# Applying a layer norm on ScalarE by pairs of batches instead of on VectorE batch by batch

**Profile.** One profiled execution on the slowest core, in us unless ns is written; L12 is line 12 of the kernel. 1 busy time (PEld: TensorE's weight loads), 2 busy tenths in 40 slices (PEclk: granted clock), 3 DMA queues, 4 the chain that ended last, 5 costly groups with the idle time before them and its releaser, 6 DMA issues.

```text
span 571.7 us, 10376 instructions
## 1 busy us (share of the span) xinstructions
PE 471.6 (82%) x3178; PEld 359.4 (63%) x3178; DVE 318.8 (56%) x1031; ACT 154.0 (27%) x397; POOL 313.8 (55%) x369
## 2 busy tenths in 40 slices
PE   3999989984959999999979999999578767667291
PEld 1656744454628889888978767577346656556181
DVE  4549679978803343434333478877784534435162
ACT  5332040003304334333332311256142322222000
POOL 7995730022067777777776515644006777777141
PEclk9999899987879999999998999999779999998597
DMA  8990010171466889888886294001164886674791
GB/s 290 354 384 27 1 55 0 32 250 57 109 192 184 259 257 254 264 239 275 261 269 211 87 292 152 0 1 54 29 167 137 258 248 194 221 210 128 225 351 49
DMA packets 61047, 100.46 MB, mean 176 GB/s; under 512 B 9968, under 2 KB 41680, under 8 KB 60880
## 3 DMA queue, kind: packets, MB, share of 16 engines
q1 hardware_dynamic: 50512, 71.42, 40.7%
q0 software_dynamic: 10496, 28.56, 16.4%
HBM read 75.49 MB, written 24.46 MB: 175 GB/s over the span
## 4 chain that ended last, share of the span: by engine, by line
PE 42%; DVE 17%; POOL 13%; issue 10%; DMA 9%; SPq 3%; ACT 3%; DVEq 0%; POOLq 0%; ACTq 0%
PE bank L1100 10%; PE bank L1108 9%; POOL e_y_rows L1059 6%; POOL arena L1053 5%; DMA arena<-e_y_rows 4%; DVE arena L679 3%; DVE acc L670 3%; PE bank L324 3%; SPq L1205 3%; PE bank L1089 3%; DMA arena<-token_rows,arena 3%; DMA e_y_rows<-arena 2%; PE bank L1488 2%; POOL arena L596 2%; PE bank L1030 2%
## 5 line engine op out<-in xcount | busy, mean ns | idle before, releaser
L1053 POOL DMA_INDIRECT arena<-token_rows,arena x104 | 101.0, 971 | 86.3 <-issue 29.9
L1059 POOL DMA_INDIRECT e_y_rows<-arena x104 | 102.8, 989 | 36.0 <-issue 28.5
L1100 PE MATMUL bank<-arena 128*88 128x128 f32 (+1 forms) x832 | 112.8, 279 | 0.4 <-ACT arena L1132 0.3
L1100 PEld LDWEIGHTS bank<-arena 128*88 128x88 f32 (+1 forms) x832 | 100.6, 164 | 1.3 <-ACT arena L1132 1.1
L1108 PE MATMUL bank<-arena 88*128 88x256 f32 (+1 forms) x336 | 92.5, 389 | 3.2 <-DVE arena L1183 3.0
L1132 ACT ACTIVATE arena<-bank 128x256 f32<-128x256 f32 x104 | 39.9, 384 | 133.6 <-PE bank L1089 133.4
L1089 PE MATMUL bank<-ident,arena 128*128 128x128 f32 x208 | 42.3, 288 | 33.7 <-DMA arena<-token_rows,arena 33.5
L1182 DVE TENSOR_TENSOR arena<-arena 128x1 int32<-128x1 f32 x104 | 16.8, 162 | 93.6 <-PE bank L1108 74.9
L1108 PEld LDWEIGHTS bank<-arena 88*128 88x128 f32 (+1 forms) x336 | 57.1, 195 | 7.6 <-issue 3.2
L1089 PEld LDWEIGHTS bank<-ident,arena 128*128 128x128 f32 x208 | 28.9, 148 | 49.2 <-DMA arena<-token_rows,arena 21.7
L204 POOL TENSOR_SCALAR veps<-mv 128x1 f32<-128x1 f32 x36 | 12.7, 352 | 83.1 <-DVE mv L199 82.8
(11 more groups left out here) (236 smaller groups left out, 745.4 us busy)
## 6 DMA issues: line engine op xcount, KB each, us to landing
arena<-in_up_dram SPq DMA_DIRECT2D x32, 352.0 KB
arena<-in_down_dram SPq DMA_DIRECT2D x32, 352.0 KB
e_y_rows<-acc SPq DMA_DIRECT2D x7, 1024.0 KB, 10.3
arena<-e_y_rows SPq DMA_DIRECT2D x8, 896.0 KB, 11.1
arena<-e_y_rows SPq DMA_DIRECT2D x8, 768.0 KB, 10.1
arena<-in_up_dram SPq DMA_DIRECT2D x16, 384.0 KB, 3.5
arena<-in_down_dram SPq DMA_DIRECT2D x16, 192.0 KB, 3.7
arena<-in_filters_dram SPq DMA_DIRECT2D x1, 2048.0 KB, 12.4
```

The costliest lines, as they stand in the source:

```text
L1053: pool.indirect_dma_start(out=m.xg[:, x % m.span, :], out_offset=None, in_=rows, in_offset=bass.IndirectOffsetOnAxis(ap=m.list[:, x:x + 1] ...
L1059: pool.indirect_dma_start(out=m.y_rows, out_offset=bass.IndirectOffsetOnAxis(ap=m.home[:, x % SLOTS:x % SLOTS + 1], axis=0), in_=m.y[:, x ...
L1100: mm = pe.matmul(bank[2 + x % 2][0:m.im, i * P:(i + 1) * P], m.ring_up[:, x % SLOTS, c0:c0 + m.im], m.xgT[:, x % 2, d, :], start=(d == 0), ...
```

**Starting point.**

- time, median of 3 runs: 571.11 us (570.99 to 575.03)
- profiled execution: 573.61 us, its span 571.7 us
- TensorE matmul busy: 471.6 us (82%)
- VectorE busy: 318.8 us (56%)
- GpSimd busy: 313.8 us (55%)
- ScalarE busy: 154.0 us (27%)
- mean granted TensorE clock: 0.935

**Reference program.**

```python
def _layernorm(x, axis=-1, eps=1e-05):
    m = jnp.mean(x, axis=axis, keepdims=True)
    v = jnp.var(x, axis=axis, keepdims=True)
    return (x - m) / jnp.sqrt(v + eps)

# x, ctx_2048: (8, 128, 256) float32
x = _layernorm(x + _L0_attn_ref(x, ...), axis=-1)
x = _layernorm(x + _L0_xattn_ref(ctx_2048, ctx_2048, x, L0_xattn_ssm_kernel, L0_xattn_D, 8), axis=-1)   # the second norm
x = _layernorm(x + _L0_ffn_ref(x, L0_ffn_gate_w, ...), axis=-1)   # 64 experts, top 6, and a shared expert
# then retention, cross attention and 32 experts (top 8), each with its norm
```

**Patch.** ScalarE applies the second norm to batches 0 to 5 from PSUM, as `x * rstd + shift`. GpSimd makes `rstd` and `shift = -mean * rstd` for batches 0 and 1, 2 and 3, 4 and 5 together, and `rstd` alone for batches 6 and 7. VectorE applies the last two. Statistics, transposes and halves stay; ScalarE's high halves of pairs 0 and 1 come behind its batches 3 and 5.

```diff
@@ stage2_act
-            for p in range(4):
+            for b in range(6):
+                act.wait_ge(done.rstd, n2.rstd + b // 2 * 2 + 2)
+                act.activation(X[:, b, :], bank[2 + b % 4][:, 0:D], ACT.Identity, scale=rstd[:, b:b + 1], bias=shift[:, b:b + 1]
+                               ).then_inc(done.x, 1)
+                if b >= 3 and b % 2:
+                    norm_hi(act, n2, b // 2 - 1)
+            act.wait_ge(before_in, 16)
+            act.activation(before[:, :], before_f[:, :], ACT.Copy).then_inc(tables3_half, 1)
+            for p in range(2, 4):
                 norm_hi(act, n2, p)
-                if p == 1:
-                    act.wait_ge(before_in, 16)
-                    act.activation(before[:, :], before_f[:, :], ACT.Copy).then_inc(tables3_half, 1)
@@ stage2_dve
                 if b < B:
                     dve.wait_ge(conv_turned, b + 1)
                     norm_stats(dve, chain, n2, b, bank[2 + b % 4][:, 0:D])
-                if b >= 1:
+                if b == 7:
+                    dve.wait_ge(done.x, n2.x + 6)
+                if b >= 7:
                     norm_apply(dve, n2, b - 1, bank[2 + (b - 1) % 4][:, 0:D])
                 if b >= 4 and b % 2 == 0:
                     norm_lo(dve, n2, b // 2 - 2)
@@ stage2_pool
-            for b in range(B):
-                norm_rstd(pool, chain, n2, b)
+            norm_rstds(pool, chain, n2)
```

**Estimate beforehand.** No engine is full; the bound is the dependent chain through VectorE's statistics of batch 7, started 3.3 us later by two stalls: 571.1 + 3.3 = 574.4 us. Predicted 574.3 us, range 572.4 to 576.2.

**Effect.** The edit cost 0.71% of the run time.

Over ten runs of each, the kernel went from a median of 573.22 us (570.99 to 575.65) to 577.16 us (573.92 to 580.06). The ratio is 1.0071 with a 95% interval of 1.0051 to 1.0091: slower by 3.9 us, between 2.9 and 5.2.

The account below looks back on a forecast made before the run.

Parts of the forecast that it names:

- The sum of the stage: Second norm, before routing: VectorE stalls twice at low halves, so statistics of batch 7 start near 135.45 us, 3.3 us later.
- the first stall: VectorE's low half of pair 0, behind batch 4's statistics: batch 5's statistics start at 130.75 us instead of 129.43.
- The second stall: VectorE's low half of pair 1, between statistics of batches 6 and 7: the latter start near 135.45 us instead of 132.14.
- The way to the end: From the last logits through routing to the kernel's end: nearly all of the 3.3 us comes out.
- The rival: Pair latency hides behind TensorE's products, VectorE keeps its shed 3.1 us: about 568 us; faster by over 1% given 0.02.
- TensorE's longer gaps: TensorE idles longer between its work; this may cost some tenths of a us more.

**Why the prediction had the mechanism right and the time too low.**

- **The main cause.** The change made the kernel 3.9 us slower (573.2 to 577.2) because it made VectorE wait, in its own queue, for a high half that ScalarE was keeping back. ScalarE wrote the high half of pair 1 only behind the applications of batches 4 and 5, and these started 1.8 us after the second aggregate, when GpSimd had made root and shift. VectorE, with the low half of pair 1 between the statistics of batches 6 and 7, stood for 2.43 us. With nothing altered but the place of ScalarE's high halves, straight behind their own pair, the kernel took 573.4 us against 572.9 before (ratio 1.0007, 0.9983 to 1.0032), where the change has 1.0071 (1.0051 to 1.0091). With VectorE's low halves put one batch later instead, it took 574.4 us (ratio 1.0027, 1.0000 to 1.0053).
- **Two queues, each in its order.** "PSUM — Partial Sum Buffer" of the Trainium skill, section Engine vs sequencer instructions, says that the queues of ScalarE, VectorE and GpSimd are strictly first in, first out. The trace agrees: VectorE idled 2.43 us with batch 7's bank ready behind the instruction that waited; batch 7's matmuls had ended at about 130.9 us.
- **The sum of the stage.** Forecast: VectorE stalls twice, in front of the low halves of pairs 0 and 1, and the statistics of batch 7 start 3.3 us later. Measured: 133.71 against 132.14 us, from first matmuls at 120.64 and 120.54, which is 1.5 us; but the execution profiled before had lost 1.3 us to a half clock that the one after did not have, so at the same, full clock it is 2.8 us. Of the 3.3 us, 1.3 were put down to the first stall. At the full clock batch 5's statistics were 0.9 us later (8.48 us after the stage's first matmul, against 7.58 in the run with needless work put in front of batch 7, which up to there is the kernel before); VectorE did not stand in front of the low half of pair 0, but 2.72 us in front of batch 4's statistics, whose bank TensorE filled only after the first pair had been applied and transposed. The second stall was there as described and brought the other 1.9 us. At the half clock, which the rows of the forecast came from, the first one fits better too: in the run with the low halves later, which had that clock and up to there is the changed kernel, the high half of pair 0 ended 1.04 us behind the aggregate of batch 4 (130.74 against 129.70 us). An estimate from these rows, with VectorE standing there, puts batch 5's statistics 1.2 us later than before and batch 7's 3.1 us.
- **The way to the end.** Forecast: nearly all of it comes out. Measured: 3.57 us of needless work in VectorE's queue in front of batch 7's statistics lengthened the kernel by 3.6 us (2.0 to 5.3). In the profiled executions the time from the first gather of token rows to the end is 412.8 us before and 413.2 after; over the six traces it lies between 410.3 and 413.9 (410.7 with the needless work), so single traces cannot show a difference of a microsecond there.
- **The step that failed.** The forecast was 571.1 + 3.3 = 574.4 us, in a range of 572.4 to 576.2; 577.2 us came. The 3.3 us hold within the measurement: the difference is 3.9 us, between 2.9 and 5.2. The starting value did not: 571.1 us was the median of three runs, from 570.99 to 575.03, and more runs put the same kernel at 573.2 (ten) and 572.9 (thirty-two). From 573.2 the same sum gives 576.5; the rest of the 2.8 us that were missing is 0.6 us of the difference, inside its interval. A range narrower than the scatter of the three runs, built upon the lower of them, was too narrow.
- **The rival** that VectorE keeps the 3.1 us that it sheds and ends at 568 us did not come. VectorE's busy time did fall, by 2.9 us, but even with the stall taken away the kernel was no faster than before (573.4 us against 572.9). In that run VectorE idled 1.67 and 1.02 us in front of the statistics of batches 4 and 6, whose banks TensorE filled behind the transposes of the pair before; in the kernel before it idled 0.52 us and nothing there. Each pair still took 1.8 us from the second aggregate to its application. Where VectorE itself had to wait for such pairs, with the roots by pairs and all applications left on VectorE, it idled 1.83, 1.82 and 1.80 us and the kernel took 577.2 us against 572.9.
- **Left open.** The stage accounts for 2.8 us at the full clock, the median difference is 3.9. Whether the remaining 1.1 us is scatter (the interval begins at 2.9) or a small cost elsewhere was not settled. The forecast had left some tenths to TensorE's longer gaps. The mean granted clock of the changed kernel's ten executions is 0.922 on average, that of the 32 of the kernel before 0.927, and the profiled execution has the highest of the ten, 0.934. Whether that difference comes from this stage, and what it costs, no run shows.

**What to carry to other kernels.**

When work moves to an idle engine, write down the order of both queues and ask of each waiting instruction what stands in front of the one that releases it. Here a relief of 2.9 us on VectorE became a loss of 3.9 us, because a copy that was ready waited behind work that was not; putting that copy ahead of the work took the loss away. And when only a few runs of the kernel before are at hand, forecast the difference first, and let the range of the time be no narrower than those runs.

**What the runs showed of the hardware.**

- TensorE's clock at the start of this stage was not the same from one execution to the next, with the same work before it. In the profiled executions of the kernel before and of the one after, TensorE had done 0.04 and 0.05 us of work in the 2.2 us ahead of the first matmul; then came about 1 us of matmuls at the full clock (0.99 and 1.00) in both, and the next 3.5 us ran at a granted clock of 0.52 in the one and 1.00 in the other, the levels of 1.2 and 2.4 GHz. In the kernel before it was worth 1.3 us, nearly as much as the 1.5 us by which the two traces differ there. "TensorE: Matmul & The Clock Gate" of the Trainium skill, in The HAM clock gate, says that the point at which the clock rises to its full level varies from run to run. What these two traces show is the fall, which came in the one execution and not in the other.
- ScalarE applied two batches of 128 x 256 from PSUM back to back in 1.02 us; VectorE, where it had two back to back, took 0.99 us. "Trainium Architecture — The Big Picture" of the Trainium skill, section The five engines, in one table, has VectorE up to about three times faster per element in simple arithmetic; for this float32 tile out of PSUM the rows show next to no difference.
- From VectorE's second aggregate to ScalarE's start it took 1.8 us, with four operations of GpSimd on two numbers per partition in between: 0.72 us for the root and 0.20 to 0.24 us for each of the others in the trace of the changed kernel, about 1.4 us in all; the rest lies before, between and behind them.
